# Attention output of an AdaLN block computed with features on partitions, its gate turned, its variance from a sum of squares

## The edit

- The attention output is made turned: the values and the state are the held operand, the score blocks and the queries are streamed, and `ps_o` holds features on partitions. The gate's product is turned in the same way, in two halves.
- The two transposes of the gated output are gone; ScalarE and VectorE split it straight from SBUF.
- The mean comes from two further columns of the projection's weights (1/256 each). The mean square comes from squares made on GpSimd and multiplied by a column of 1/256 on TensorE. `bn_stats` and `bn_aggr` of the gated output are gone, and three small VectorE operations after the projection take their place.
- The transposes of the second norm's rows move from the end of a step to the next one, behind the value products. The residual update and its statistics move further back in VectorE's order, and GpSimd's order is changed.

```diff
@@ -52,6 +52,8 @@
 FREE = 512
 WCOLS = 3 * E + HD
 ATTN_KIB = 131
+WO_COLS = E + 2
+SQUARE_AT = E + 4
 LATE_KIB = 69
 WP_OWN = 7
 WP_MID = 12
@@ -217,8 +219,10 @@
         og = place("og", [P, 2, E])
         lnw_mean = place("lnw_mean", [P, KT])
         yb_rows = place("yb_rows", [P, E])
-        wo_hi = place("wo_hi", [P, KT, E], F32R)
-        wo_lo = place("wo_lo", [P, KT, E], F32R)
+        wo_hi = place("wo_hi", [P, KT, WO_COLS], F32R)
+        wo_lo = place("wo_lo", [P, KT, WO_COLS], F32R)
+        squares = place("squares", [P, 2, E])
+        per_feature = place("per_feature", [P, 1])
         modT = place("modT", [P, 4, KT, B])
         gate_rows = place("gate_rows", [P, E])
         tg = place("tg", [P, 4, E])
...
@@ -496,7 +502,7 @@
         def turned(written):
-            return ps_f[1] if written < FFN_LAG else ps_qk
+            return ps_f[1] if written <= FFN_LAG else ps_qk
         def batch_of(t):
@@ -621,8 +627,12 @@
         @block.gpsimd
         def _(pool):
             pool.memset(nhalf[:], -0.5).then_inc(nhalf_set, 1)
+            pool.memset(per_feature[:], 1.0 / E).then_inc(nhalf_set, 1)
             pool.memset(v_bd[:], 0.0).then_inc(vbd_zero, 1)
-            pool.wait_ge(nhalf_set, 1)
+            pool.wait_ge(nhalf_set, 2)
+            pool.tensor_copy(wo_hi[:, :, E:WO_COLS], per_feature[:].unsqueeze(1).broadcast_to((P, KT, 2)))
+            pool.tensor_scalar(wo_lo[:, :, E:WO_COLS], per_feature[:].unsqueeze(1).broadcast_to((P, KT, 2)), 0.0, None,
+                               ALU.mult)
             def power(i, t):
@@ -670,6 +680,30 @@
                         split_gate_input(0)
+                t = tiles(step, 4)
+                if t is not None:
+                    pool.wait_ge(og_ready, t + 1)
+                    wait(pool, y_ps, t - 1)
+                    pool.tensor_tensor(squares[:, t % 2, :], og[:, t % 2, :], og[:, t % 2, :], ALU.mult).then_inc(squares_ready, 1)
+                t = tiles(step, 5)
+                if t is not None:
+                    power(0, t)
+                t = tiles(step, 6)
+                if t is not None:
+                    pool.wait_ge(h3_hi_ready, t + 1)
+                    cols = slice(t * P, (t + 1) * P)
+                    pool.tensor_tensor(h3_lo[:, :, cols], h3T[:, t % 2], h3_hi[:, :, cols].bitcast(F32),
+                                       ALU.subtract).then_inc(h3_lo_ready, 1)
+                if step in (3, 4, 5):
+                    x_power(step - 1)
                 t = tiles(step, 5)
                 if t is not None:
                     power(1, t)
@@ -681,23 +715,6 @@
                     pool.wait_ge(xh_ready, t + 1)
                     wait(pool, xh3_ready, done(step, 5))
                     pool.tensor_tensor(x_all[:, t, :], x_all[:, t, :], yb_rows[:], ALU.add).then_inc(xb_ready, 1)
-                t = tiles(step, 6)
-                if t is not None:
-                    pool.wait_ge(h3_hi_ready, t + 1)
-                    cols = slice(t * P, (t + 1) * P)
-                    pool.tensor_tensor(h3_lo[:, :, cols], h3T[:, t % 2], h3_hi[:, :, cols].bitcast(F32),
-                                       ALU.subtract).then_inc(h3_lo_ready, 1)
-                if step in (3, 4, 5):
-                    x_power(step - 1)
-                t = tiles(step, 4)
-                if t is not None:
-                    power(0, t)
                 if step in PAT_STEPS:
...
@@ -754,10 +771,9 @@
                 t = tiles(step, 5)
                 if t is not None:
-                    act.wait_ge(ogT_ps, t + 1)
-                    wait(act, x1T_ps, done(step - 1, 5))
+                    act.wait_ge(og_ready, t + 1)
                     wait(act, y_ps, t)
-                    act.activation(z_hi[:].rearrange("p k n -> p (k n)"), turned(step - 1)[:, E:2 * E], ACT.Copy).then_inc(z_hi_ready, 1)
+                    act.activation(z_hi[:].rearrange("p k n -> p (k n)"), og[:, t % 2, :], ACT.Copy).then_inc(z_hi_ready, 1)
                 gelu(step - 1, GROUPS - 1)
@@ -795,11 +811,10 @@
                 t = tiles(step, 6)
                 if t is not None:
                     act.wait_ge(x1T_ps, t + 1)
-                    wait(act, z_lo_ready, done(step, 5))
                     if t == 0:
                         act.wait_ge(mod_ready, 4)
                     wait(act, h3_lo_ready, t - 1)
-                    x1_ps = turned(step - 1)
+                    x1_ps = turned(step)
                     for k in range(KT):
                         last = act.activation(h3T[:, t % 2, k, :], x1_ps[:, k * P:(k + 1) * P], ACT.Identity,
                                               scale=modT[:, 3, k, 0:1], bias=modT[:, 2, k, 0:1])
...
@@ -1003,19 +1017,23 @@
                 for s in range(2):
-                    rows = slice(s * CH, (s + 1) * CH)
+                    cols = slice(half * P + s * CH, half * P + (s + 1) * CH)
                     if t or s:
                         bd = state_bd[:, t % 3, 0] if s else state_bd[:, (t - 1) % 3, 1]
-                        mm(ps_o[rows, half * P:(half + 1) * P], qT[:, t % 3, half, rows], bd[:, half, :],
-                           half == 0, False)
-                for r in range(4):
-                    at = (8 * half + 2 * r) * HD
-                    for s in range(2):
-                        rows = slice(s * CH, (s + 1) * CH)
-                        last = mm(ps_o[rows, at:at + 2 * HD], blocks[:, t % 2, r // 2, (half * 2 + s) * 2 + r % 2, :],
-                                  v_bd[:, t % 4, s, at:at + 2 * HD],
-                                  half == 0 and r == 0 and s == 0 and t == 0, half == KT - 1 and r == 3)
+                        mm(ps_o[:, cols], bd[:, half, :], qT[:, t % 3, half, s * CH:(s + 1) * CH],
+                           half == 0 and s == 0, False)
+                    for r in range(4):
+                        at = (8 * half + 2 * r) * HD
+                        last = mm(ps_o[2 * r * HD:2 * (r + 1) * HD, cols], v_bd[:, t % 4, s, at:at + 2 * HD],
+                                  blocks[:, t % 2, r // 2, (half * 2 + s) * 2 + r % 2, :],
+                                  half == 0 and s == 0 and t == 0, half == KT - 1 and s == 1)
                 return last
+            def sums_of_squares(t):
+                for k in range(KT):
+                    mm(ps_o[:, SQUARE_AT:SQUARE_AT + 1], squares[:, t % 2, k * P:(k + 1) * P], per_feature[:], k == 0, k == KT - 1)
             def head_products(t):
@@ -1125,6 +1143,18 @@
                     last.then_inc(v_ps, 1)
+                t = tiles(step, 6)
+                if t is not None:
+                    if t == 0:
+                        pe.wait_ge(mod_ready, 4)
+                        pe.wait_ge(wo_ga_ready, 1)
+                    pe.wait_ge(xh3_ready, t + 1)
+                    wait(pe, h3T_ready, t)
+                    if step > FFN_LAG:
+                        pe.wait_ge(gelu_done, 2)
+                    turn(xh3[:, t % 2, :], KT, into=turned(step)).then_inc(x1T_ps, 1)
                 t = tiles(step, 4)
                 if t is not None:
                     pe.wait_ge(bd_ready[0], t + 1)
@@ -1164,7 +1194,7 @@
                     wait(pe, og_ready, done(step, 4))
                     terms_o = [(a, w, k) for k in range(KT) for a, w in ((z_hi, wo_hi), (z_hi, wo_lo), (z_lo, wo_hi))]
                     for i, (a, w, k) in enumerate(terms_o):
-                        last = mm(ps_o[:, 0:E], a[:, k, :], w[:, k, :], i == 0, i == len(terms_o) - 1)
+                        last = mm(ps_o[:, 0:WO_COLS], a[:, k, :], w[:, k, :], i == 0, i == len(terms_o) - 1)
                     last.then_inc(y_ps, 1)
@@ -1222,7 +1252,9 @@
                     pe.wait_ge(gT_ready, t + 1)
                     if t == 0:
                         pe.wait_ge(wg2_steps, 4)
-                    mm(ps_v[:, 0:E], g_T[:], wg2_x[:]).then_inc(gate_ps, 1)
+                    for k in range(KT):
+                        last = mm(ps_v[:, k * P:(k + 1) * P], wg2_x[:, k * P:(k + 1) * P], g_T[:], k == 0)
+                    last.then_inc(gate_ps, 1)
                 ffn(step, 3)
@@ -1241,23 +1273,9 @@
                 t = tiles(step, 4)
                 if t is not None:
-                    pe.wait_ge(og_ready, t + 1)
-                    if t == 0:
-                        pe.wait_ge(mod_ready, 4)
-                        pe.wait_ge(wo_ga_ready, 1)
-                    wait(pe, z_lo_ready, t)
-                    wait(pe, h3T_ready, done(step, 6))
-                    if step >= FFN_LAG:
-                        pe.wait_ge(gelu_done, 2)
-                    turn(og[:, t % 2, :], KT, into=turned(step)[:, E:2 * E]).then_inc(ogT_ps, 1)
-                t = tiles(step, 5)
-                if t is not None:
-                    pe.wait_ge(xh3_ready, t + 1)
-                    wait(pe, h3T_ready, t)
-                    wait(pe, z_lo_ready, done(step, 5))
-                    turn(xh3[:, t % 2, :], KT, into=turned(step)).then_inc(x1T_ps, 1)
```

(77 more changed lines are left out.)

## The program it belongs to

```python
h = _layernorm(x) * (1 + ca) + sa
q, k, v = silu(h @ Wq), silu(h @ Wk), h @ Wv        # 16 heads of 16, q and k rotated (rope)
energy = einsum('bhnd,bhmd->bhnm', q, k) * tril
out = einsum('bhnm,bhmd->bhnd', energy, v)          # back to [n, 256]
out = out * sigmoid(h @ Wg1 @ Wg2)
mu = out.mean(-1); var = ((out - mu) ** 2).mean(-1)
out = (out - mu) / sqrt(var + EPS) * ln_w + ln_b
x = x + ga * (out @ Wo)
h = _layernorm(x) * (1 + cb) + sb
acts = gelu(einsum('bsd,nd->bsn', h, input_patterns)).mean(axis=1)
# top-k of acts, a product with process_input_weights, top-k, process_values,
# output weights, top-k, and one row of output_patterns per sequence:
x = x + gb * row
```

## Baseline

| what | value |
|---|---|
| time, median of 3 runs | 173.54 us (173.08 to 174.36) |
| profiled execution | 172.6 us, its span 170.7 us |
| TensorE busy | 160.9 us (94%) |
| weight loads busy | 116.2 us (68%) |
| VectorE busy | 110.8 us (65%) |
| ScalarE busy | 90.3 us (53%) |
| GpSimd busy | 45.2 us (26%) |

### One profiled run, no edit

One profiled execution on the slowest core, in us unless ns is written; L12 is line 12 of the kernel. 1 busy time (PEld: TensorE's weight loads), 2 busy tenths in 40 slices (PEclk: granted clock), 3 DMA queues, 4 the chain that ended last, 5 costly groups with the idle time before them and its releaser, 6 DMA issues.

```text
span 170.7 us, 4372 instructions; the slowest of 8 cores (168.1 to 170.7 us)
## 1 busy us (share of the span) xinstructions
PE 160.9 (94%) x1626; PEld 116.2 (68%) x1626; DVE 110.8 (65%) x372; ACT 90.3 (53%) x254; POOL 45.2 (26%) x83
## 2 busy tenths in 40 slices
PE   6899999989999999999999999999999999959990
PEld 2156578868898979887888888888865445425560
DVE  3278987989898999984360415800668667726732
ACT  3036655867978879797535656444561006502400
POOL 4135110816373818352407132000000000001000
PEclk9999999999999999999999999999999999996999
DMA  4999895030303030221000000000899403995004
GB/s 113 215 278 335 256 289 169 6 123 4 123 4 123 8 123 18 110 63 63 0 0 0 0 4 2 0 0 0 257 306 360 190 4 79 297 314 178 0 4 123
DMA packets 10885, 19.38 MB, mean 113 GB/s; under 512 B 1088, under 2 KB 7920, under 8 KB 10480
## 3 DMA queue, kind: packets, MB, share of 16 engines
q1 hardware_dynamic: 10576, 19.03, 35.8%
q10 hardware_dynamic: 288, 0.07, 0.2%
HBM read 18.57 MB, written 0.52 MB: 112 GB/s over the span
## 4 chain that ended last, share of the span: by engine, by line
PE 78%; DMA 8%; DVE 7%; issue 2%; POOL 1%; ACT 1%; DVEq 0%; SPq 0%; POOLq 0%
PE ps_f L924 33%; PE ps_o L924 11%; PE ps_s L924 10%; PE ps_qk L924 7%; DMA wout_sb<-wout_t 6%; PE ps_v L924 6%; PE ps_t L999 4%; PE ps_t L924 3%; PE ps_f L999 2%; DMA x_all<-x 2%; DVE high L1794 1%; PE ps_v L1208 1%; POOL x_rstd L637 1%; DVE blocks L1504 1%; PE ps_t L1393 1%
## 5 line engine op out<-in xcount | busy, mean ns | idle before, releaser
L749 ACT ACTIVATE ps_f<-ps_f 128x512 f32<-128x512 f32 x31 | 18.1, 583 | 20.8 <-PE ps_f L924 20.8
L924 PE MATMUL ps_f<-h_hi,pat_hi 128*128 128x512 f32 x62 | 24.6, 397 | 0.0
L924 PE MATMUL ps_f<-h_hi,pat_lo 128*128 128x512 f32 x62 | 24.2, 391 | 0.0
L924 PE MATMUL ps_f<-h_lo,pat_hi 128*128 128x512 f32 x62 | 24.2, 390 | 0.0
L924 PE MATMUL ps_t<-filler,ones_b 128*128 128x512 bf16 (+1 forms) x58 | 16.7, 376 | 0.0
L630 POOL TENSOR_TENSOR rstd<-var_eps,nhalf 128x1 f32<-128x1 f32 x16 | 8.8, 551 | 26.7 <-DVE var_eps L1425 26.7
L722 POOL CAST digits_b<-digits 128x20 bf16<-128x20 int32 (+4 forms) x5 | 1.7, 338 | 49.6 <-DVE digits L1764 49.6
L924 PEld LDWEIGHTS ps_f<-h_hi,pat_lo 128*128 128x128 f32 x62 | 11.6, 188 | 2.5
L924 PEld LDWEIGHTS ps_f<-h_hi,pat_hi 128*128 128x128 f32 x62 | 11.6, 188 | 2.4
L924 PEld LDWEIGHTS ps_f<-h_lo,pat_hi 128*128 128x128 f32 x62 | 11.7, 188 | 2.2
L1504 DVE TENSOR_TENSOR blocks<-ps_s,later_sb 128x512 f32<-128x512 f32 x16 | 10.2, 681 | 0.6 <-PE ps_s L924 0.6
(11 more groups left out here) (277 smaller groups left out, 390.6 us busy)
## 6 DMA issues: line engine op xcount, KB each, us to landing
wp_own<-wp_t SPq DMA_DIRECT2D x7, 512.0 KB, 3.3
wp_over<-wp_t SPq DMA_DIRECT2D x1, 2560.0 KB, 13.6
pat_raw<-pat_t SPq DMA_DIRECT2D x1, 2048.0 KB, 11.4
wp_over<-wp_t SPq DMA_DIRECT2D x1, 2048.0 KB, 18.2
outpat_sb<-outpat SPq DMA_DIRECT2D x1, 2048.0 KB, 16.0
wmod_sb<-wmod SPq DMA_DIRECT2D x1, 1024.0 KB, 10.5
wout_sb<-wout_t SPq DMA_DIRECT2D x1, 1024.0 KB, 10.9
wmod_sb<-wmod SPq DMA_DIRECT2D x2, 256.0 KB, 4.6
```

What stands on the lines that cost most here:

```text
L749: act.activation(group_bank(n)[:, :], group_bank(n)[:, :], ACT.Gelu, accum_out=acc[:, b, j, half:half + 1]).then_inc(gelu_done, 1)
L924: return pe.matmul(out_ap, lhsT, rhs, start=start, stop=stop, skip_group_check=True)
```

## A guess before measuring

From about 41 to 74 us the kernel was taken as bound by TensorE (7.91 us a step), VectorE close behind (7.30). 173.5 + 1.7 (longer loop) - 0.8 (later steps) = 174.4 us, between 171.2 and 176.6.

## Timing with the edit

Change in run time: +7.9%.

The changed kernel took 186.57 us (median) against 173.95 us: 1.0785 times as long, 95% interval 1.0729 to 1.084. The ratio is formed from the fast runs alone, so it is not quite the quotient of the two medians (1.0725). The medians lie 12.6 us apart; 174.4 us had been predicted.

What follows compares the result with a forecast made beforehand.

Steps and rivals of the forecast that it cites:

- TensorE's own work hardly moves; the attention products get 0.2 us cheaper.: Attention step on TensorE: the 40 products, 1.49 us before, save 0.2 as turned quarter-array products may overlap; net zero to -0.2.
- The transposes go, the sums of squares come, the gate in halves adds a little: about even.: TensorE, each step: two transposes save 0.3 us, four sum-of-squares instructions cost about 0.3, the gate in two halves 0.1 to 0.3.
- The residual update starts 1.15 us later, what follows it 0.7.: VectorE after the output product: three chained operations, 0.5 us with waits, then GpSimd's power, 0.55, delay the update some 1.15.
- 0.20 of an overlapped pair: VectorE's small operations: an overlapped pair takes 0.20 us, taken to suggest near 0.14 for each of the three chained ones.
- the 0.45 us credited for operations moved or gone: VectorE after the update's start: feature cast of 0.28 us done meanwhile, one aggregation and one epsilon gone; delay 0.7, not 1.15.
- The rotation has a slack of 0.36 us, so the loop grows by 0.35.: Rotation ends at 50.80, TensorE turns it at 51.16; the loop grows about 0.35 us in some five steps, +1.7 us.
- In the later steps TensorE's saving counts.: Four to five later steps, where feed-forward products fill TensorE: its saving of up to 0.2 us each counts, -0.8 us.
- The strongest way to the other side: 170.5 us.: Loop stays within slack, attention products fall 0.5 us, transposes go free: 0.4 us by 8 steps saved; faster by over 1%, chance 0.2.

## Looking back

### Why the prediction was wrong

The kernel became 1.0785 times as long, 12.6 us by the medians, where less than 1 us had been forecast. Two causes of nearly equal size make most of it, both in the same loop of an attention step, which grew from 7.91 to 10.00 us. First, in the attention products full-array products (the state, 128 x 128 weights) and quarter-array products (the blocks, 128 x 32 weights) now alternate, seven changes in a tile, each costing 0.14 us: with nothing but their order changed, all state products first, the 40 instructions fell from 2.50 to 1.66 us and the kernel from 1.0785 to 1.0452 times the time before. Second, the variance comes from the output product and holds up VectorE: with the statistics made a step earlier again, it fell to 1.0407, and TensorE's waits in the step were gone. With both undone it took 1.0135.

- **"TensorE's own work hardly moves; the attention products get 0.2 us cheaper."** This step failed first. The argument counted streamed columns and let quarter-array products overlap. They are cheap: 32 block instructions in a row took 0.58 us, 18 ns each, and 64 quarter-array instructions followed on each other at 14 ns. What the argument put at nothing was the order. In the kernel before all 40 instructions had one form (128 x 64 weights) and took 1.49 us. In the changed one they switch between two forms, and each switch costs: orders with seven, five and one change took 2.26, 1.98 and 1.42 us, all with the statistics made early. With the state products cut into quarter-array ones as well, no change was left, the products took about 1.0 us and the kernel 1.0046 times as long as before. A rival, that blocks wait for the state's sums in the same columns, is out: they cost the same when they were moved to other columns, and nothing when both were quarter-array products on the same columns. The Trainium skill, page TensorEngine Tiling (Array Packing), section Key Properties, says that changing the tiling mode, not just the tile, drains the TensorE; the runs agree, with 0.14 us for one change here.
- **"The transposes go, the sums of squares come, the gate in halves adds a little: about even."** Nearly right, a little low. With both causes undone TensorE needed 8.14 us a step for 7.91, with the attention products 0.07 us cheaper than before, so the rest came to 0.30 us more. The sums of squares alone took 0.54 us a tile in these steps for four instructions that stream one column each; 0.3 had been assumed.
- **"The residual update starts 1.15 us later, what follows it 0.7."** The mechanism was right and the size too small. The update started 1.38 us after the product: the two small operations that read PSUM show 0.22 us each and not 0.14, and they run strictly one after the other. The Trainium skill, page Perfetto Trace Analysis, section Optimizing Scalar/DVE Operations, gives VectorE a larger data-access overhead on PSUM than on SBUF; the trace agrees, with 0.22 us for the PSUM readers and 0.15 for the one that reads SBUF. The forecast had called 0.14 half of the 0.20 of an overlapped pair, where half is 0.10; either is too small. And the 0.45 us credited for operations moved or gone was only 0.18: from the start of the update to the start of the masking of the state took 1.45 us after and 1.63 before. So all that follows came 1.2 us later.
- **"The rotation has a slack of 0.36 us, so the loop grows by 0.35."** The wrong path was followed. The rotation feeds the turn behind the attention products, but the score blocks feed the attention products themselves, and they were tighter. Before, the last block was masked at 57.18 us and the products began at 57.65. The handover itself takes 0.3 us: that long it took where TensorE stood waiting for the blocks (62.71 to 63.03 in the changed kernel, and 60.24 to 60.57 with the late variance put into the kernel before). Other handovers from VectorE to TensorE are shorter (0.04 us from the state's mask, 60.61 to 60.65); several waits stand in the code ahead of the attention products, but why this one takes longer was not tested. What was left was less than 0.2 us. The loop is then: output product, VectorE up to the blocks, attention products, turn, output product. Both causes lie on it in a row, so they add: 5.4 + 0.3 + 2.5 + 1.8 = 10.0 us. Before, the same way round was 4.2 + 0.3 + 1.5 + 1.8 = 7.8 us, just under the 7.91 of TensorE's own work. With the late variance put into the kernel before, together with the orders of VectorE and GpSimd that go with it, the sum is 5.4 + 0.3 + 1.6 + 1.8 = 9.1 us; its step took 9.06, and the kernel 1.0368 times as long. With only the order of the attention products changed it is 5.4 + 0.3 + 1.7 + 1.8 = 9.2, and the step took 9.16.
- **"In the later steps TensorE's saving counts."** There was none to count; the attention products cost more there too (2.26 us for 1.49 in the step where feed-forward products fill the rest), and these later steps took 2.9 us more together where 0.8 less had been forecast.
- **"The strongest way to the other side: 170.5 us."** It named a faster kernel only (and 0.4 us in eight steps is 3.2, which gives 170.3). A chance of one in three was given to a time over 1% longer, but a slower attention product was in no branch, and the range up to 176.6 had no room for it.

These rows show the tight handover. In the kernel before, the blocks in the timeline and, in the chain, the products that need them:

```profile
55.90 1.28 DVE L1504 TENSOR_TENSOR blocks<-ps_s,later_sb 128x512 f32<-128x512 f32 x2
```

```profile
57.65 1.49 PE ps_o L924 x40
```

In the changed kernel, the blocks whose products begin at 63.03:

```profile
61.43 1.28 DVE L1521 TENSOR_TENSOR blocks<-ps_s,later_sb 128x512 f32<-128x512 f32 x2
```

A small part is not settled. In the profiled executions the slowest core of the changed kernel took 184.5 us, the median core of either die 181.7 and 181.5; before these were 170.7, 169.3 and 169.1. So some 1.4 us of the difference sits in the slowest core alone. Windows of that core and then of core 3 (start:end, length, then the busy time of TensorE, weight loads, VectorE, ScalarE and GpSimd, granted clock, DMA share, GB/s):

```profile
84.00:88.00 4.00, 4.00 (x37) 3.25 (x37) 1.46 (x4) 1.20 (x4) 0.61 (x1) 0.50 0.18 16
```

```profile
84.00:88.00 4.00, 3.95 (x43) 3.16 (x44) 2.38 (x8) 2.67 (x8) 0.74 (x2) 1.00 0.37 114
```

Its TensorE was granted half the clock (1.2 GHz) in that stretch, right after the steps in which it had idled 0.73 us in ten, while core 3, with the same idle times, kept 2.4 GHz. Whether those idle times bring the drop on was not tested.

### What to carry to other kernels

When small products are packed into parts of the array, keep products of one form together: sort them, or cut the larger ones to the smaller form, even if that makes more instructions (64 quarter-array instructions took about 1.0 us, 40 of alternating form 2.26). When an operand's statistics move behind a product, find the loop that the steps run in and add up the whole way round it, through the engine that is nearly as busy as the first; take the slack at every handover of that engine, and the smallest counts.

### What the runs showed of the hardware that was not expected

- A change between full-array (128 x 128) and quarter-array (128 x 32) products costs 0.14 us of TensorE, by three orders of the same 40 instructions.
- Quarter-array products of 64 columns in 32-bit floats go at 14 ns an instruction when they run together (eight in 0.11 us), and full-array ones of the same 64 columns at 0.11 us (eight and one change of form in 1.01 us).
- Four instructions with full weights and one streamed column took 0.54 us behind the state products (64 x 64) and 0.34 behind feed-forward products (128 x 128). Whether a change of form makes this difference too was not tested.
